# A block of a small vision tower in fp32r: two steps of the feed-forward pair loop reordered, one weight split started later

## The edit

In the pair loop, TensorE's step `db` of the former pair moves ahead of `pe`, and `da` of the next pair ahead of `pc`, for pairs 1 to 5; in pair 6, `pf` of pair 7 comes forward to between `pe` and `pc`, and `da` of pair 7 goes behind `pd`; pair 7 begins with `pg`. ScalarE and VectorE follow: the signs for `da` and `db` are made before the copy `pe`, the second ReLU half (`hb`) comes before the read-out of `pa` and `pb`. GpSimd's split of the projection weight waits for both halves of the features and for the sums of squares, where it waited for the patches' low half. No instruction is added or removed.

```diff
             if p > 0:
-                pe_order += ([("pf", p), ("pg", p), ("pe", p), ("db", p - 1), ("pc", p)] + [("da", p + 1)] * (p + 1 < NP)
-                             + [("pd", p)])
+                pe_order += [("pf", p)] * (p < NP - 1) + [("pg", p)]
+                pe_order += [("db", p - 1), ("pe", p)] if p < NP - 1 else [("pe", p), ("db", p - 1)]
+                pe_order += [("da", p + 1)] * (p < NP - 2) + [("pf", p + 1)] * (p == NP - 2) + [("pc", p), ("pd", p)]
+                pe_order += [("da", p + 1)] * (p == NP - 2)
                 pool_order += [("S", p)]
-                act_order += [("pf", p)] + [("ha", p + 1)] * (p + 1 < NP)
+                act_order += [("pf", p)] * (p < NP - 1) + [("ha", p + 1)] * (p + 1 < NP)
...
             if p == NP - 1:
-                act_order += [("last", 0), ("pe", p), ("last", 1)]
+                act_order += [("last", 0), ("pe", p), ("last", 1), ("db", p)]
...
             elif p > 0:
-                act_order += [("pe", p), ("da", p + 1)]
+                act_order += [("da", p + 1), ("db", p), ("pe", p)]
                 dve_order += [("pg", p)]
+            else:
+                act_order += [("db", p)]
...
-            act_order += [("pc", p), ("db", p)]
-            if p + 2 < NP:
-                act_order += [("sb", p + 2), ("pa", p + 2)]
+            act_order += [("pc", p)] + [("sb", p + 2)] * (p + 2 < NP)
             if p == 6:
-                act_order += [("rs", 0)]
+                act_order += [("rs", 0), ("pf", p + 1)]
                 dve_order += [("rs", 0)]
-            act_order += [("hb", p)]
-            dve_order += [("pd", p)] + [("pb", p + 2)] * (p + 2 < NP) + [("hb", p)]
+            act_order += [("hb", p)] + [("pa", p + 2)] * (p + 2 < NP)
+            dve_order += [("pd", p), ("hb", p)] + [("pb", p + 2)] * (p + 2 < NP)
...
                     pool.wait_ge(m_done, 3)
-                    pool.wait_ge(u1_lo, 2)
+                    pool.wait_ge(xa_done, 2)
+                    pool.wait_ge(sqa_done, 1)
                     nc.gpsimd.tensor_scalar(wp_hi[:], wp_raw[:], 1.0, 0.0, ALU.mult, ALU.add).then_inc(wph_done, 1)
```

## The program it belongs to

```python
def reference(x, blocks, w_qkv, w_proj, b_proj, up_weight, down_weight, up_scale, down_scale, output_scale):
    h = _L0_tok_ref(blocks, x)                       # (4, 256, 512): distances of patches to 512 blocks
    h = h + _L0_attn_ref(_layernorm(h), w_qkv, w_proj, b_proj)   # linear attention, 16 heads of 32
    h = h + _L0_ffn_ref(_layernorm(h), ...)
    return h

def _L0_ffn_ref(x, ...):
    hidden = relu(einsum('bsd,hd->bsh', x, sign(up_weight)) * up_scale)        # 512 -> 2048
    return einsum('bsh,dh->bsd', hidden, sign(down_weight)) * down_scale * output_scale
```

## Baseline

| what | before |
|---|---|
| time, median of 3 | 196.45 us (195.94 to 196.75) |
| profiled execution, its own time | 196.39 us |
| its span | 194.6 us |
| PE busy | 185.8 us (95%), 856 matmuls |
| VectorE, ScalarE, GpSimd busy | 125.0, 111.4, 76.4 us |
| granted TensorE clock | 1.00 in every stretch asked for |
| chain that ended last | PE 79%, DVE 13%, ACT 4% |
| first of the two 128x256 feature multiplies on VectorE (L759), start 22.56 us | 0.41 us |

### Profiler output for the unedited kernel

The page is one execution under the profiler, slowest core; times in us unless marked ns, Lnnn a source line. Parts: engine busy times, 40 slices in busy tenths (PEclk is TensorE's granted clock), DMA queues, the critical chain, the costliest instruction groups (busy, mean ns, idle before and its releaser), DMA issues.

```text
span 194.6 us, 2579 instructions
## 1 busy us (share of the span) xinstructions
PE 185.8 (95%) x856; PEld 147.2 (76%) x856; DVE 125.0 (64%) x230; ACT 111.4 (57%) x197; POOL 76.4 (39%) x94
## 2 busy tenths in 40 slices
PE   7999997999999999789999999999999999999991
PEld 7666576798898887557787878787878788888780
DVE  5797999857575578994536363655653457774474
ACT  5386772454374477767837374746555569476500
POOL 7488093001950788756606060606053000740000
PEclk9999999999999999999999999999999999999999
DMA  5995094075010000699000000000000000220023
GB/s 126 368 387 198 0 291 145 0 218 214 3 48 6 0 5 0 217 294 336 18 3 0 0 2 3 0 0 0 0 0 3 0 0 0 108 86 22 0 80 139
DMA packets 11068, 16.16 MB, mean 83 GB/s; under 512 B 1328, under 2 KB 5424, under 8 KB 11056
## 3 DMA queue, kind: packets, MB, share of 16 engines
q1 hardware_dynamic: 10976, 15.74, 23.6%
q10 hardware_dynamic: 80, 0.26, 0.5%
HBM read 13.90 MB, written 2.10 MB: 82 GB/s over the span
## 4 chain that ended last, share of the span: by engine, by line
PE 79%; DVE 13%; ACT 4%; POOL 1%; issue 1%; ACTq 0%; POOLq 0%
PE ps L956 25%; PE ps L966 25%; PE ps L1041 10%; PE ps L1020 4%; PE ps L1033 3%; PE ps L1104 3%; DVE xa L759 2%; PE ps L931 2%; PE ps L910 2%; PE ps L999 1%; DVE z_lo L839 1%; ACT h_sb L517 1%; DVE st L733 1%; DVE k_lo L790 1%; POOL z_raw L447 1%
## 5 line engine op out<-in xcount | busy, mean ns | idle before, releaser
L966 PE MATMUL ps<-dn_sgn,hid_hi 128*128 128x512 f32 x64 | 25.0, 391 | 0.8 <-DVE hid_lo L865 0.8
L966 PE MATMUL ps<-dn_sgn,hid_lo 128*128 128x512 f32 x64 | 24.9, 390 | 0.0
L874 DVE SCALAR_TENSOR_TENSOR b_lo<-up_raw,b_hi 128x512 fp32r<-128x512 f32 x16 | 13.0, 813 | 10.3 <-ACT b_hi L535 10.2
L856 DVE SCALAR_TENSOR_TENSOR hid<-ps,us,s 128x512 f32<-128x512 f32 x8 | 6.0, 752 | 16.8 <-PE ps L956 16.8
L465 POOL TENSOR_TENSOR s_even<-sgb_even 128x256 fp32r<-128x256 f32 x4 | 3.0, 742 | 30.9 <-ACT sgb_even L612 30.7
L966 PEld LDWEIGHTS ps<-dn_sgn,hid_hi 128*128 128x128 f32 x64 | 12.0, 188 | 3.8 <-issue 1.2
L966 PEld LDWEIGHTS ps<-dn_sgn,hid_lo 128*128 128x128 f32 x64 | 12.0, 188 | 2.5
L478 POOL TENSOR_TENSOR h_sb<-scaled,h_sb 128x512 f32<-128x512 f32 x4 | 5.9, 1482 | 20.3 <-DVE scaled L774 20.3
L956 PE MATMUL ps<-z_hi,s_even 128*128 128x512 f32 x32 | 13.0, 406 | 0.8 <-DVE z_lo L839 0.8
L956 PE MATMUL ps<-z_hi,s_odd 128*128 128x512 f32 x32 | 13.0, 407 | 0.0
L1041 PE MATMUL ps<-wp_hi,at_hi 128*128 128x512 f32 x32 | 13.0, 407 | 0.0
(11 more groups left out here) (206 smaller groups left out, 540.4 us busy)
## 6 DMA issues: line engine op xcount, KB each, us to landing
up_raw<-w_up SPq DMA_DIRECT2D x8, 512.0 KB, 7.1
w_sb<-w_qkv SPq DMA_DIRECT2D x6, 512.0 KB, 7.4
dn_raw<-w_down SPq DMA_DIRECT2D x2, 1024.0 KB, 10.8
out<-h_sb SPq DMA_DIRECT2D x8, 256.0 KB, 2.0
dn_raw<-w_down SPq DMA_DIRECT2D x1, 1536.0 KB, 7.8
wp_raw<-w_proj SPq DMA_DIRECT2D x1, 1024.0 KB, 11.2
dn_raw<-w_down SPq DMA_DIRECT2D x1, 512.0 KB, 3.2
uf_raw<-uf_t ACTq DMA_DIRECT2D x1, 256.0 KB, 4.5
```

Of the source, the lines that this page charges most:

```text
L856: nc.vector.scalar_tensor_tensor(hid[:, 1, :], ps[:, c_bank, :], us[:, 2 * i + 1:2 * i + 2], s2[:], op0=ALU.mult, op1=ALU.add).then_inc(c2 ...
L874: nc.vector.scalar_tensor_tensor(lo, kept(i), 0.0, hi.bitcast(f32), op0=ALU.max, op1=ALU.subtract).then_inc(es_low, 1)
L966: last = mm(ps[:, banks[n], :], half[:, n * P:(n + 1) * P], signs, start=(start and part == 0), stop=(done is not None and part == 1))
```

## Forecast, written ahead of the run

TensorE was taken to bound the kernel nearly everywhere, so only its stalls could be regained: 1.4 (attention) + 0.2 (pair 6) + 0.5 (pair 7) = 2.1 us, so 194.4 us, range 193.4 to 195.3.

## Measured

Faster: a run takes 0.71% less time than it did.

The changed kernel takes 195.08 us (median of four runs, 194.68 to 195.25) against 196.50 us before (195.94 to 196.75): ratio 0.9929, 95% interval 0.9903 to 0.9956, so 0.7% or 1.4 us faster.

A forecast was written before the change was run, and what follows sets the result against it.

The forecast's parts named there:

- The first term: Attention stage: holding the weight split until the features exist removes TensorE's 1.28 us wait, with its restart about 1.4 us.
- The strongest way to slower: Attention stage: the moved split blocks VectorE for 4.91 us beside `vk`; about 198.8 us; slower overall given 0.05.
- The reason given: Attention stage: VectorE operations beside the moved split read PSUM, the blocked one SBUF alone, so blocking got little weight.
- The step foretold: Pairs 1 to 5: moving `db` removes about 0.18 us per pair, a new `pa` stall costs about 0.22; no gain.
- side case: Pair loop: should the `pa` stall not bite, another 0.9 us goes, giving 193.5 us.
- The pulled-forward `pf` removes about 0.5: Pair 7: its 12 and 4 matmuls run 0.24 and 0.30 us over; `pf` brought forward removes about 0.5 us.
- pair 6 another 0.2: Pair 6: with no `pa` behind it, moving `db` ahead of `pe` gains 0.2 us.

## Afterwards

### Why the prediction was right, and where it was not

The forecast was 194.4 us (193.4 to 195.3), faster; the kernel takes 195.08 us, faster by 1.4 us in place of 2.1. Its sum was 1.4 us from the attention stage, 0.7 us from the last two of the eight pairs of products in the feed-forward loop, and nothing from pairs 1 to 5. The first term was right. The loop as a whole cost 0.13 us (74.80 to 74.93 us) where 0.7 were foreseen, so the time lies only 0.2 us inside the upper end of the range; it stayed inside because the attention term was two thirds of the sum.

**The main cause, foreseen in kind and size.** The gain comes from the weight split on GpSimd, which no longer runs while VectorE makes the attention's features. In the kernel before, the second feature multiply took 4.10 us and TensorE waited 1.28 us for what follows it; after, it takes 0.42 us and the wait is gone. The stage was foreseen to give 1.4 us and gave 1.43 (4.17 to 2.74 us between two fixed matmuls). With the split's wait alone changed the kernel took 194.57 us, ratio 0.9884 to the kernel before; with the loop's reorder alone it took 196.62 us, ratio 1.0001. So the reorder gains nothing. As the multiply ended 0.28 us after GpSimd's subtraction in the kernel before, it was held until that instruction was over. The forecast laid all of this on the subtraction; the squares ahead of the multiply were held too, by the split's first operation (1.23 us beside it, 0.68 without). VectorE thus lost 4.2 us, of which TensorE felt 1.4: VectorE now waits 1.89 us ahead of `vk`, and `vk` is ready 0.9 us before TensorE comes to it. The Trainium skill, "SBUF — State Buffer", section "SBUF: two separate sides", says that VectorE and GpSimd share a port pair under an exclusive lock, held for a whole instruction, and that a VectorE operation with two SBUF inputs needs it against a GpSimd operation that reads SBUF. The trace agrees: the blocked multiply and the squares had two SBUF inputs, and `vk` and `k_lo`, with one input in PSUM, took as long beside the same split as without it (0.71 and 0.64 us).

**The strongest way to slower did not come.** It was that the moved split would block VectorE 4.91 us later in the stage. The operations there kept their durations, and VectorE even waited 1.89 us for TensorE. The reason given, that these operations read PSUM and the blocked one SBUF alone, was nearly right: in the kernel before, the sums `sqa` read SBUF alone and took 0.69 us beside the subtraction, as without it. What the blocked operations had in common is two SBUF inputs.

**Pairs 1 to 5: right that they gain nothing, and the loss not counted.** The step foretold was that moving the down step `db` ahead of the product `pe` removes one stall per pair while moving `da` from behind `pc` makes another, ahead of `pa` of the pair after next, which waits for ScalarE to read the same PSUM bank. It happened: 24 matmuls took 5.60 us before and 5.69 after. The two were set equal in the sum though their estimates were 0.18 and 0.22 us; measured, the five pairs lost 0.33 us. That the new stall is this wait is shown by the swap of `pb` and `pa`, which puts eight matmuls in place of four between `pc` and `pa`: the 24 matmuls fell to 5.44 us, and the loop got 1.57 us shorter. The forecast's side case, 0.9 us more gain in pairs 1 to 5 without this stall, was right too: from `pf` of pair 1 to `pf` of pair 6 the kernel before took 50.80 us, the one with the swap 49.87.

**Pairs 6 and 7: the step that failed.** "The pulled-forward `pf` removes about 0.5", and pair 6 another 0.2, counted the stalls that go and none that come. The stalls that go were read rightly, some 0.7 us. But pulling `pf` of pair 7 forward and sending `da` behind `pd` left one short product between `pe` and `pc` of pair 6, and put ScalarE's copy for `pf` ahead of the high half that `db` needs. These two stalls give back some 0.5 us. The pairs gained 0.20 us (15.24 to 15.04), and with these two pairs put back in the old order they took 15.25 us and the kernel 195.39. The same test that was made for `pa` in pairs 1 to 5, what is left between a product and the next use of its bank, was not made for `pc` in pair 6. The 0.5 us of this term and the 0.33 us of pairs 1 to 5 are more than the 0.7 us by which the time missed.

### What to carry to other kernels

When an in-order engine has several steps that each wait for a read-out of the step before, moving filler work ahead of one step takes it from another: list every such gap, before and after, and price the fillers that are left in it. A long VectorE operation beside a GpSimd one, where the same shape is short elsewhere, is a wait hidden in busy time; where TensorE in turn waits for it, move the GpSimd work to a stretch where VectorE reads PSUM. When a change has two parts, time each alone: here one wait gave all of it, and the larger part gave nothing.

### What the runs showed beyond that

The loop's reorder freed VectorE of the same kind of wait and gained nothing by it. In the kernel before, VectorE's low halves (`hid_lo`, two SBUF inputs) lay beside GpSimd's sums of signs:

```profile
114.21 0.73 POOL L468 TENSOR_TENSOR s_even<-sga_even,sgb_even 128x256 fp32r<-128x256 f32 x1
...
114.33 1.17 DVE L869 SCALAR_TENSOR_TENSOR hid_lo<-hid,hid_hi 128x512 fp32r<-128x512 f32 x1
```

After the reorder the same operation takes 0.69 us:

```profile
111.85 0.69 DVE L872 SCALAR_TENSOR_TENSOR hid_lo<-hid,hid_hi 128x512 fp32r<-128x512 f32 x1 [0.70 <-ACT hid_hi L673]
```

Over the sixteen of them that is 14.5 to 11.0 us, 3.5 of the 8.0 us by which VectorE's busy time fell. With the loop alone changed they took 11.0 us as well, and the kernel 196.62 us: in the kernel before, TensorE's list of waits names `hid_lo` only once, for a 0.8 us wait ahead of the first pair. So a wait hidden in busy time is worth what the engine behind it waits for, and no more.

A small lateness cost TensorE more than itself: in the full change `pc` of pair 6 started 0.04 us behind the pace (0.27 us after the matmul ahead, not 0.226), and the matmul behind it followed after 0.33 us, so 0.04 us late became 0.15 us lost. The granted clock was 1.00 in this stretch, so the clock is not the cause; what is stays open.

The stretch ahead of the attention stage varies by more than the effects studied here: the first `v_sb` matmul started between 28.30 and 30.60 us in the six profiled executions, with no edit to TensorE's steps there, while the stretches behind it repeated within 0.15 us where the code was the same. So a part of a change is best measured between two events on TensorE, and the whole by the timed runs.
